# Expert part of an attention and mixture-of-experts layer: TensorE's program unrolled, each tile's expert number loaded once, one tile ahead

### Which function is being tuned?

```python
def ffn(hid, gate_w, u, g, d):              # B*S = 2048 tokens, H = 1024, 16 experts, INTER = 112
    x = hid.reshape(-1, H)
    probs = softmax(x @ gate_w.T)
    vals, idx = top_k(probs, 2)
    w = zeros(bs, 16).at[rows, idx].set(vals / sum(vals))
    gate_out = (x @ g.T).reshape(bs, 16, 112)
    up_out = (x @ u.T).reshape(bs, 16, 112)
    h = silu(gate_out) * up_out
    out = einsum('bei,hei,be->bh', h, d.reshape(H, 16, 112), w)

x = x + xattn(layernorm(x), ctx, ctx, positions, Wq, Wk, Wv, Wo)   # 32 query heads, 8 key heads
x = x + ffn(layernorm(x), gate_w, u, g, d)
```

### What was edited?

TensorE's program for the expert part has no loop any more: all 47 steps stand one after the other, with constant tile numbers. Each tile's expert number is loaded once, before the transposes of that tile, and is kept in a register for the first and the second products; before, it was loaded ahead of each. The programs of the other engines keep their loops.

```diff
                 def expert(i):
-                    return pe.value_load(owner[0:1, bass.ds(i, 1)], min_val=0, max_val=NE - 1)
+                    return pe.value_load(owner[0:1, i:i + 1], min_val=0, max_val=NE - 1)
+
+                experts = {0: expert(0)}
 
                 pe.matmul(ps_h[0][0:1, :NST], ident[:, P - 1:P], keep["listed_token"][:], start=True, stop=True).then_inc(last_ready, 1)
                 turn_x(0, 0)
 
-                def step(i, par, before, after):
-                    if before:
-                        turn_h(i - 1, 1 - par)
-                    first_products(i, par, expert(i))
-                    if after:
-                        turn_x(i + 1, 1 - par)
-                    if before:
-                        second_products(i - 1, 1 - par, expert(i - 1))
-
-                steps(pe, step)
+                for i in range(NST):
+                    if i:
+                        turn_h(i - 1, (i - 1) % 2)
+                    first_products(i, i % 2, experts[i])
+                    if i + 1 < NST:
+                        experts[i + 1] = expert(i + 1)
+                        turn_x(i + 1, (i + 1) % 2)
+                    if i:
+                        second_products(i - 1, (i - 1) % 2, experts.pop(i - 1))
                 last = NST - 1
                 turn_h(last, last % 2)
-                second_products(last, last % 2, expert(last))
+                second_products(last, last % 2, experts.pop(last))
```

### What did one profiled run look like?

One profiled execution on the slowest core, in us unless ns is written; L12 is line 12 of the kernel. 1 busy time (PEld: TensorE's weight loads), 2 busy tenths in 40 slices (PEclk: granted clock), 3 DMA queues, 4 the chain that ended last, 5 costly groups with the idle time before them and its releaser, 6 DMA issues. The chain is left out here.

```text
span 1235.2 us, 22019 instructions
## 1 busy us (share of the span) xinstructions
PE 1084.7 (88%) x7513; PEld 890.9 (72%) x7514; DVE 708.4 (57%) x1397; ACT 529.5 (43%) x1481; POOL 565.6 (46%) x774
## 2 busy tenths in 40 slices
PE   6977899999766999999999999879469998999995
PEld 5876678888555888888888888658256776776773
DVE  5976677673366688888888888746821111111111
ACT  4310321121166777777777777405223222223221
POOL 5520353444467666666666656400423433433432
PEclk9989799999978999999999999989569999999998
DMA  7331543626676846657475751289937777777776
GB/s 275 150 103 68 188 135 96 179 85 141 176 164 142 180 124 168 166 143 171 121 175 128 179 135 55 89 312 426 274 111 154 155 166 148 160 168 154 154 166 103
DMA packets 91459, 197.27 MB, mean 160 GB/s; under 512 B 8368, under 2 KB 50352, under 8 KB 89776
## 3 DMA queue, kind: packets, MB, share of 16 engines
q1 hardware_dynamic: 77840, 146.89, 41.4%
q0 software_dynamic: 13536, 49.29, 18.7%
HBM read 132.71 MB, written 63.44 MB: 159 GB/s over the span
## 5 line engine op out<-in xcount | busy, mean ns | idle before, releaser
L900 POOL TENSOR_SCALAR a_prob<-a_prob,a_inverse 128x256 f32<-128x256 f32 x512 | 240.6, 489 | 164.8 <-DVE a_inverse L912 164.8
L858 ACT ACTIVATE a_prob<-a_s,a_neg_max 128x256 f32<-128x256 f32 x512 | 235.6, 473 | 72.9 <-DVE a_neg_max L984 71.9
L1514 PE MATMUL e_g<-gu,e_x_t 128*128 x752 | 155.0, 360 | 7.3 <-issue 4.8
L1514 PEld LDWEIGHTS e_g<-gu,e_x_t 128*128 128x128 f32 x752 | 140.5, 193 | 28.0 <-issue 27.5
L806 PE MATMUL a_t<-ident,a_prob 128*128 128x128 f32 x1024 | 139.6, 281 | 23.9 <-POOL a_prob L900 23.5
L984 DVE TENSOR_REDUCE a_neg_max<-a_s 128x4 f32<-128x1024 f32 x128 | 152.9, 1195 | 6.7 <-PE a_s L795 6.6
L1484 POOL DMA_INDIRECT out<-e_y,kept_token x47 | 74.6, 1586 | 178.1 <-DVE e_y L1589 145.5
L806 PEld LDWEIGHTS a_t<-ident,a_prob 128*128 128x128 f32 x1024 | 117.3, 144 | 31.1 <-POOL a_prob L900 29.2
L836 PE MATMUL a_o<-a_w_hi,a_c_hi 128*128 128x512 f32 x256 | 112.0, 438 | 4.8 <-DVE a_x L932 4.2
L529 PE MATMUL q_q<-rounded,q_w_hi 128*128 128x512 f32 (+1 forms) x256 | 102.9, 402 | 2.5 <-DVE q_x_lo L565 2.5
L858 ACT ACTIVATION_READ_ACCUMULATOR a_prob<-a_s,a_neg_max 128x1 f32 x512 | 104.3, 204 | 0.0
(11 more groups left out here) (203 smaller groups left out, 1944.7 us busy)
## 6 DMA issues: line engine op xcount, KB each, us to landing
rounded<-q_scr SPq DMA_DIRECT2D x128, 256.0 KB, 5.5
gu<-gu SPq DMA_DIRECT2D x8, 1792.0 KB, 17.0
kv_raw<-ctx_t SPq DMA_DIRECT2D x16, 512.0 KB, 6.4
space<-x SPq DMA_DIRECT2D x16, 512.0 KB, 5.3
q_scr<-q_q_hi SPq DMA_DIRECT2D x32, 256.0 KB, 2.6
q_scr<-q_q_lo SPq DMA_DIRECT2D x32, 256.0 KB, 3.3
rounded<-k_scr SPq DMA_DIRECT2D x32, 256.0 KB, 8.1
a_x<-x SPq DMA_DIRECT2D x8, 1024.0 KB, 6.4
```

Source lines behind the costliest of these rows:

```text
L858: e = act.activation(prob[:, n % RING, r, :], ps_s[n % 2][:, r, :], ACT.Exp, bias=neg_max[:, n % RING, r:r + 1], accum_out=total[:, n % RI ...
L900: e = pool.tensor_scalar(prob[:, n % RING, r, :], prob[:, n % RING, r, :], inverse[:, n % RING, r:r + 1], 1.0, ALU.mult, ALU.mult)
L1514: mm = pe.matmul(ps_g[par][:].rearrange("p a b -> p (a b)"), x_t[par][:, k, :], gu[:, k, bass.ds(e * G, G)], start=k == 0, stop=k == KC - 1)
```

### How fast was the old version?

| | |
|---|---|
| median of 3 runs | 1239.79 us (1237.99 to 1239.92) |
| profiled execution, its own time | 1236.88 us |
| profiled span | 1235.2 us |
| TensorE busy | 1084.7 us, 88% |
| VectorE, ScalarE, GpSimd busy | 57%, 43%, 46% |
| expert part | from about 911 us to the end |
| TensorE busy from 1000 to 1040 us | 37.19 of 40 us, granted clock 1.00 |
| DMA share in that stretch | 0.77 |
| TensorE idle before `e_g` in the whole part | 7.3 us, of it 4.8 us "issue" |
| TensorE idle before `e_x` in the whole part | 12.2 us, of it 11.9 us on the gather |
| gather, add: median from issue to landing | 6.1 us, 6.3 us (1000 to 1060 us) |

### What was predicted before the run?

TensorE's loop was taken to cost time, with a three-tile gather cycle as the new limit: 6.87 to 6.06 us on 42 tiles, 34 us at most, 14.9 at least. With 19 us taken as gain: 1221 us, range 1209 to 1234.

### Did it help?

Run time went down by 1.0%.

The changed kernel takes 1228.04 us (median of 8 runs, 1222.01 to 1233.77), the kernel before 1239.86 us (8 runs, 1237.19 to 1243.83): ratio 0.9896, 95% interval 0.9874 to 0.9917. It is 11.8 us faster. The profiled execution has a span of 1224.6 us.

What follows compares the result with a forecast made beforehand.

Steps and rivals of the forecast that it cites:

- the loss belongs to the loop, not to the loads: TensorE, expert part: idle time comes once a pass, from jump, refetch and register address; long tile 8.01 us, short 5.73 us.
- part of the gain would return as waits on DMA: Expert part: later gathers turn part of the gain into DMA waits, so 19 us, nearer the lower end of 14.9 to 34.
- the floor: Least gain in the expert part, 14.9 us: issue gaps of 10.1 us before the second products and 4.8 us before the first.
- the pace that the gathers allow: Gathers of xn rows close a cycle over three tiles: 18.2 us with the long tile at 5.73 us, 6.06 us a tile.
- The 20.47 us that the prediction started from: Before the change, from one arrival-bound transpose to the next, three tiles on: 1053.42 - 1032.95, with one long tile in it.
- Adds that wait for earlier adds: Scatter-adds that wait at a change of expert, named as the limit behind the gather cycle, with no size given.
- the 6.87 us that stood for them: Average of TensorE's looped tiles of 8.01 and 5.73 us; falling to 6.06 on 42 tiles would be 34 us.
- The way to slower that was named: Load latency bare before transposes, about 1.1 us on 47 tiles, 52 us, against at most 48 us: 1258 us; slower 0.06.

### Why was the prediction right in direction and wrong in cause?

The prediction was 1221 us, range 1209 to 1234, and the kernel took 1228.04 us against 1239.86. The time lies in the range and the direction is right, but the forecast gain of 19 us was 11.8 us, and the cause that was named is not the cause. That the direction came out right is in good part luck: the change took the loop away and moved the loads in one, and taking the loop away alone did not make the kernel faster.

**The main cause.** Before, TensorE loaded the tile's expert number twice, each time right ahead of the products that use it. The change loads it ahead of the transposes of the next tile instead, where there is matrix work in between, and that is the whole gain: the loop kept, with one load per tile at the new place, took 0.9892 of the time before (0.9850 to 0.9934), and the full change takes 0.9896 (0.9874 to 0.9917). TensorE's program unrolled with both loads at their old places took 1.0048 (1.0021 to 1.0075). And it is the place of the loads, not their number: with a second load per tile put back beside the first, ahead of the transposes, the ratio was 0.9911 (0.9880 to 0.9941) and no wait for issue came back. Ahead of the weight loads of the products the change took 26.2 us of idle time away (first products, `e_g`, 28.0 to 16.5 us; second products, `e_y`, 38.8 to 24.1 us), and 18.2 us came back ahead of the transposes, as waits for the gather.

**The step that failed: "the loss belongs to the loop, not to the loads."** It was read from two things. First, long and short tiles took turns, 8.01 and 5.73 us, at the rhythm of a loop over two tiles. With four tiles per pass they still took turns in places, 8.06 and 5.73 us, and with no loop at all, 8.10 and 5.73 us, so the rhythm was not the jump's. The trace of the kernel before shows it too: the long tile was the second of its pass at 988.97 us (8.07 us) and the first at 1049.41 us (8.01 us), and in some stretches no tiles took turns. Second, the two unrolled tiles at the end were 5.73 us apart although they load twice too. But the short tiles inside the loop loaded twice too, and they stood in a loop: that row could not tell a loop from a load. One short distance shows only that loads can be hidden, not that they always are. The Trainium skill says, in "Runtime: NRT & Kernel Launch", section "Instruction fetch mechanics", that a taken branch stalls on a fetch when its target lies outside the window of instructions held; the loop with one early load is as fast as the unrolled program (0.9892 and 0.9896 of the time before), so no run here shows such a stall, for a loop of two tiles on TensorE whose pace the gathers hold.

**When the load costs.** With each gather issued one place earlier in the otherwise unchanged kernel before (0.9762 of its time, 0.9727 to 0.9797), no transposes waited for their gather but those of the first tile, and the issue time before the loads of the second products' weights fell from 37.8 to 24.1 us with the number's load still at its old place. So the load behind the transposes costs where they have been held up by a gather. The single gaps agree: in the unrolled kernel with both loads at their old places all 12 gaps before second products, and in the kernel before all 15, stand behind transposes whose weight loads had waited for the gather, be it for 0.18 us. The load ahead of the first products costs with or without such waits: with early gathers, loop and two loads, its 10.5 us stayed (26.6 us against 16.1 us in the changed kernel with early gathers). Here alone the loop has a part: with both loads late but the program unrolled that idle time was 19.4 us, and a loop without the late load had 16.4 us, so it takes the late load and the loop together to make most of it. Whether the loop's part is the jump or the load's address, which a register holds there, stays open, as does how long one load takes by itself: the load is no row of the profile. The section "Sequencer Loop" of the Trainium skill's page "Advanced Engine Details and Errata" says that engine instructions are read and queued while control instructions run; the timeline without gaps with two loads beside each other agrees with that. That the queue had run out behind held-up transposes would fit their 0.70 us gaps, but no row shows the queue.

**The size: gain lost to the gather.** That part of the gain would return as waits on DMA was foreseen, and it did: ahead of the transposes the matmuls waited 11.9 us for their gathers before and 27.6 us after, and their weight loads stood idle 21.8 and 40.0 us. But the term was too small, in two places. The first is the floor: the 14.9 us of matmuls waiting for issue (4.8 us before the first products, 10.1 us before the second) were taken as the least gain. They went to nothing, and the gain was 11.8 us all the same, as waits for the gather took from them too. The second is the pace that the gathers allow, put at 18.2 us for a cycle over three tiles, 6.06 us a tile. The chain of the changed kernel closes over two tiles instead: transposes, second products, their copy, the issue of the add, the gather that stands behind that add in GpSimd's order, the next transposes. Three such rounds in a row took 12.54, 12.78 and 12.45 us, 6.2 to 6.4 us a tile. The 20.47 us that the prediction started from were one tile without a wait for a gather (6.95 us) and such a round (13.52 us, from 1039.90 to 1053.42 us). Adds that wait for earlier adds were named and not priced: where one had first to land (6.06 us), three tiles took 19.92 us, 6.64 us a tile, and the chain holds four such landings. Measured from the fourth to the forty-sixth `e_h`, the 42 tiles went from 6.64 to 6.43 us each; the 6.87 us that stood for them was the average of a slow stretch. Issuing each gather one place earlier, ahead of the add of the tile before, brought the changed kernel to 0.9656 of the time before (0.9617 to 0.9695), every tile from the third on at 5.73 or 5.74 us. So the bound behind the gain was the order of issue on GpSimd, and not what the DMA engines can move.

**The way to slower that was named** was a load that stands bare ahead of the transposes, 1.1 us a tile. It did not come: TensorE shows no wait for issue before the transposes, even with two loads there.

### What carries over to other kernels?

Load a number that picks an address well ahead of its use, with queued matrix work between them; unrolling by itself bought nothing here (1.0048), and the loop with one early load gave the same gain as the full change (0.9892 and 0.9896). Before pricing a faster TensorE, follow the chain of waits through the queue that feeds it: 18.2 of 26.2 us came back as waiting for gathers that stood behind adds, and one place in the order of issue was worth more than twice the change itself (it took the ratio from 0.9896 to 0.9656). A rhythm that matches a loop's length is a hint: look over the whole trace whether the long tile keeps its place in the pass, and change the length to test it.

### What did the runs show of the hardware?

Idle time of about 2 us was in some places followed by a lower clock of TensorE, at a price above the idle time itself. In the unrolled kernel with both loads at their old places, the transposes waited 1.65 us and the second products another 0.70 us right behind them. The four second products then took 3.78 us in place of 1.88 us and the tile 10.32 us, and the stretch (us; busy time and count of PE, PEld, DVE, ACT, POOL; granted clock; DMA share; GB/s) shows the lower level, 1.2 of 2.4 GHz, mixed in:

```profile
1000.00:1040.00 40.00, 35.90 (x160) 27.38 (x159) 6.97 (x17) 9.91 (x17) 13.81 (x12) 0.91 0.70 148
```

After 1.23 and 0.64 us, at 1044.01 us of the same trace, it was 3.22 us, and the granted clock from 1040 to 1080 us was 0.96. The second gap is not what decides it. In the same trace the second products at 968.02 us, behind 1.64 and 0.64 us, took 1.98 us in a stretch at 1.00; and in the loop with one early load a single wait, of 2.10 us, had the same behind it:

```profile
932.56 1.19 PE L1506 MATMUL e_x<-ident,e_x 128*128 128x128 f32 x8 [2.10 <-DMA e_x<-xn,kept_row]
933.55 3.52 PE L1530 MATMUL e_y<-space,e_hidden_t 112*128 x4
```

The granted clock from 930 to 940 us was 0.83 there. In the changed kernel a wait of 1.65 us for the gather, at 1035.80 us, was followed by second products of 1.88 us at a granted clock of 1.00. Which idle stretches bring a fall stays open. Such falls may be part of why unrolling with two loads came out slower than the loop with two; that was not tested.
